# Reordering TensorE's work around the first two slot tiles of an expert layer

**Profile.** How to read it: one execution, slowest core, us unless ns; L and a number is a source line. 1 busy time by engine, 2 the same in 40 slices (tenths; PEclk the granted TensorE clock), 3 DMA queues, 4 the chain that set the end, 5 groups by cost and what they waited for, 6 DMA issues and landing times.

```text
span 229.0 us, 6348 instructions
## 1 busy us (share of the span) xinstructions
PE 211.3 (92%) x2123; PEld 176.6 (77%) x2123; DVE 150.3 (66%) x504; ACT 141.0 (62%) x440; POOL 129.9 (57%) x268
## 2 busy tenths in 40 slices
PE   6789999999999999999987887997999999999980
PEld 6567778778777776867864874796999999999870
DVE  2789769778686877858768587933445565555702
ACT  2488897888899888879875446651224444444300
POOL 2665474566647554561526733947777777773312
PEclk9999999999999999999999999799999999999996
DMA  6888134070411910000000004402212211121053
GB/s 182 291 280 306 63 67 168 0 232 0 161 74 27 337 54 3 1 4 0 4 3 0 1 3 116 71 3 47 58 49 46 58 40 51 45 35 35 2 186 93
DMA packets 12817, 18.30 MB, mean 80 GB/s; under 512 B 1903, under 2 KB 8435, under 8 KB 12786
## 3 DMA queue, kind: packets, MB, share of 16 engines
q1 hardware_dynamic: 10946, 14.77, 20.4%
q0 software_dynamic: 1408, 2.58, 5.1%
q10 hardware_dynamic: 432, 0.54, 0.7%
HBM read 14.20 MB, written 4.01 MB: 80 GB/s over the span
## 4 chain that ended last, share of the span: by engine, by line
PE 79%; DMA 6%; DVE 6%; POOL 3%; issue 2%; ACT 1%; POOLq 1%; SPq 0%; DVEq 0%
PE bank L1041 17%; PE bank L845 12%; PE bank L835 10%; PE bank L817 8%; PE bank L877 8%; PE bank L1052 8%; PE bank L819 6%; DMA pt_sb<-planes 2%; PE bank L1010 2%; PE bank L854 2%; DMA vec_sb<-vectors 2%; DMA slot_sb<-table,slot_row 1%; PE bank L1028 1%; DMA planes<-y_sb,y_row 1%; DVE neg_max L1201 1%
## 5 line engine op out<-in xcount | busy, mean ns | idle before, releaser
L669 ACT ACTIVATE p_sb<-bank,neg_max 128x257 f32<-128x257 f32 x128 | 59.1, 475 | 16.0 <-DVE neg_max L1201 16.0
L1201 DVE TENSOR_REDUCE neg_max<-bank 128x1 f32<-128x257 f32 x128 | 46.7, 418 | 6.4 <-PE bank L835 6.0
L678 ACT ACTIVATE pt_sb<-bank 128x512 f32<-128x512 f32 x64 | 35.0, 612 | 0.6 <-PE bank L845 0.6
L508 POOL TENSOR_TENSOR o_half<-o_masked 128x64 f32<-128x64 f32 x32 | 10.2, 320 | 44.1 <-DVE o_masked L1230 44.1
L845 PE MATMUL bank<-ident,p_sb 128*128 128x128 f32 x256 | 33.2, 273 | 0.0
L1041 PE MATMUL bank<-slot_ft,w_now 128*128 128x128 f32 x240 | 30.9, 276 | 0.0
L1041 PEld LDWEIGHTS bank<-slot_ft,w_now 128*128 128x128 f32 x240 | 29.1, 192 | 0.3 <-issue 0.3
L845 PEld LDWEIGHTS bank<-ident,p_sb 128*128 128x128 f32 x256 | 29.0, 141 | 0.3 <-issue 0.3
L745 ACT ACTIVATE slot_ft<-bank 128x128 f32<-128x128 f32 x23 | 6.4, 278 | 35.9 <-PE bank L1028 33.1
L567 POOL DMA_INDIRECT slot_sb<-table,slot_row x23 | 22.8, 991 | 9.6 <-issue 5.8
L587 POOL DMA_INDIRECT planes<-y_sb,y_row x21 | 21.5, 1023 | 11.4 <-DVE y_sb L1472 5.8
(11 more groups left out here) (212 smaller groups left out, 359.0 us busy)
## 6 DMA issues: line engine op xcount, KB each, us to landing
w_sb<-w SPq DMA_DIRECT2D x8, 512.0 KB, 4.8
ctx_sb<-ctx_keys SPq DMA_DIRECT2D x7, 512.0 KB, 4.3
wo_sb<-wo SPq DMA_DIRECT2D x8, 256.0 KB, 5.3
planes<-zero_rows SPq DMA_DIRECT2D x2, 512.0 KB, 6.8
pt_sb<-planes SPq DMA_DIRECT2D x4, 256.0 KB, 4.7
table<-rows_tok SPq DMA_DIRECT2D x4, 195.0 KB
out<-norm_tok SPq DMA_DIRECT2D x2, 256.0 KB, 2.4
x_tok<-x SPq DMA_DIRECT2D x1, 448.0 KB, 4.9
```

Source lines behind the costliest of these rows:

```text
L669: act.activation(p_sb[b % 2][:, g, :], s_bank[g][:, 0:SKV], ACT.Exp, bias=neg_max[b % 2][:, g:g + 1], accum_out=sum_last[:, 0, b, g:g + 1] ...
L678: act.activation(pt_sb[b % 2][:, t, :], pt_bank[t][:], ACT.Copy).then_inc((pt0_ready, pt1_ready)[t], 1)
L1201: dve.tensor_reduce(neg_max[b % 2][:, g:g + 1], s_bank[g][:, 0:SKV], AX.X, ALU.max, negate=True).then_inc(max_ready, 1)
```

**Starting point.**

- time, median of 3 runs: 232.37 us (231.4 to 232.68)
- the profiled execution's own time: 230.8 us
- its span in the trace: 229.0 us
- TensorE busy (PE): 211.3 us, 92%
- VectorE busy (DVE): 150.3 us, 66%
- ScalarE busy (ACT): 141.0 us, 62%
- GpSimd busy (POOL): 129.9 us, 57%
- chain that ended last, share on PE: 79%

**Task.**

```python
def _L0_ffn_ref(inputs, gate_kernel, w0, w1, wo):     # E = 8, TOPK = 2, D = 128, F = 512
    gate_logits = jnp.einsum('bsd,de->bse', inputs, gate_kernel)
    weights, selected_experts = jax.lax.top_k(gate_logits, TOPK)
    weights = jax.nn.softmax(weights)
    flat_sel = jnp.ravel(selected_experts)
    sort_idx = jnp.argsort(flat_sel)
    sorted_hidden = jnp.take(jnp.repeat(inputs_2d, TOPK, axis=0), sort_idx, axis=0)
    ...
    layer_1 = _gmm(sorted_hidden, w0, onehot)
    layer_2 = _gmm(sorted_hidden, w1, onehot)
    layer_3 = _gmm(silu(layer_1) * layer_2, wo, onehot)
    combined = jnp.take(layer_3, jnp.argsort(sort_idx), axis=0) * jnp.ravel(weights)[:, None]
    return jnp.sum(combined.reshape(-1, TOPK, D), axis=1)

x = x + _L0_ffn_ref(_layernorm(x), gate_kernel, w0, w1, wo)
```

**Modification.**

`keep_sum(1)` moves from behind the rank products to ahead of them. Of tile 1's eight one-hots GpSimd made four; it now makes one, and VectorE makes the other three with one instruction behind the slot one-hots. TensorE takes tile 1's products in another order, and behind the naming products instead of ahead of them. For tiles 2 and 3, the turn of the gathered rows comes ahead of the output product of the tile before.

```diff
             pool.wait_ge(early_rank_ready, 1)
             for s in range(EARLY):
-                for t in range(HT):
+                for t in range(HT if s == 0 else 1):
                     pool.tensor_scalar(late_at[s][:, t, :], far_slot_nos[:], early_rank[:, t, s:s + 1], None, ALU.is_equal
                                        ).then_inc(pool_at_ready[s], 1)
...
             keep_sum(0)
+            keep_sum(1)
             pe.wait_ge(chosen_ready, 1)
...
             last.then_inc(ranks_done, 1)
-            keep_sum(1)
-            def early_features(s):
-                for n in range(NT):
-                    ready, t = ((pool_at_ready, act_at_ready)[n % 2], n // 2 + HT * (n % 2))
-                    pe.wait_ge(ready[s], n // 2 + 1)
-                    last = pe.matmul((bank[3], bank[1])[s][:, 0:128], rows_tok[:, t, 0, 0:D], late_at[s][:, t, :],
-                                     start=(n == 0), stop=(n == NT - 1))
+            def early_product(s, t, start, stop):
+                return pe.matmul((bank[3], bank[1])[s][:, 0:128], rows_tok[:, t, 0, 0:D], late_at[s][:, t, :],
+                                 start=start, stop=stop)
+            def early_features_0():
+                for t in range(HT):
+                    pe.wait_ge(pool_at_ready[0], t + 1)
+                    early_product(0, t, t == 0, False)
+                    pe.wait_ge(act_at_ready[0], t + 1)
+                    last = early_product(0, HT + t, False, t == HT - 1)
+                last.then_inc(slot_turned, 1)
+            def early_features_1():
+                pe.wait_ge(pool_at_ready[1], 1)
+                early_product(1, 0, True, False)
+                for t in range(HT):
+                    pe.wait_ge(act_at_ready[1], t + 1)
+                    early_product(1, HT + t, False, False)
+                pe.wait_ge(dve_at_ready, 1)
+                for t in range(1, HT):
+                    last = early_product(1, t, False, t == HT - 1)
                 last.then_inc(slot_turned, 1)
...
-            early_features(0)
+            early_features_0()
             half_hidden(0, 0)
             half_hidden(0, 1)
-            early_features(1)
             name_slots()
+            early_features_1()
             for s in range(1, SLOT_TILES):
...
                 half_hidden(s, 1)
+                if s <= EARLY:
+                    turn_slots(s + 1)
                 if s == 1:
                     pe.wait_ge(slot_row_ready, 1)
                 project(s - 1)
-                if s <= EARLY:
-                    turn_slots(s + 1)
...
                                   slot_in_tile[:, c, :].unsqueeze(2).to_broadcast(at_all), ALU.is_equal).then_inc(at_slot_ready, 1)
+            few = [128, HT - 1, 128]
+            dve.tensor_tensor(late_at[1][:, 1:HT, :], far_slot_nos[:].unsqueeze(1).to_broadcast(few),
+                              early_rank[:, 1:HT, 1:2].to_broadcast(few), ALU.is_equal).then_inc(dve_at_ready, 1)
             dve.wait_ge(slot_row_done, 1)
```

More of the change, by code:

```diff
@@ L261, in build @@
         pool_at_ready, act_at_ready = ([sem(f"{name}{n}") for n in range(EARLY)] for name in ("pool_at_ready", "act_at_ready"))
+        dve_at_ready = sem("dve_at_ready")
         block = stack.enter_context(nc.Block())
```

**After the run.** Change in run time: -1.2%.

The changed kernel takes 228.88 us (median of 4 runs, 228.28 to 229.65) against 232.40 (4 runs, 231.4 to 232.68): a recorded ratio of 0.9875, 95% interval 0.9836 to 0.9913. On 232.4 us that is 2.9 us less, between 2.0 and 3.8; the two medians by themselves lie 3.5 us apart, inside that interval. Ratios and intervals here leave out the executions that the record counts as slow, never more than one of ten. The profiled execution took 228.28 us, with a span of 226.4 us, 2.6 less than before.

A forecast was written before the change was run, and what follows sets the result against it. The prediction took TensorE to bound the chain where the change acts and the slot tiles after it; 0.7 + 1.8 + 0.1 = 2.6 us, less 0.2, gave 2.4 us: 230.0 us, between 228.9 and 231.7, faster 0.83.

The forecast's parts named there:

- TensorE bounds the slot tiles: After the first gather: slot tiles are bound by TensorE, so a lead won before should reach the end; no size.
- The naming ahead takes 1.79 us off the way to the gather: Before the first gather: naming products ahead of tile 1's features take 1.79 us off, counted as 1.8 us.
- The turns ahead hide ScalarE's copy: At tile 2: turning ahead of the output product hides the copy and keeps the gather's lead; 0.1 us net.
- The residual product gives 0.7 us although the clock still falls: Around the ranks: moving the 1.91 us product into TensorE's nearly empty stretch gains 0.7 us; clock probably still falls afterwards.
- VectorE's three one-hots delay the gather by 0.2 us: Behind the slot one-hots: three new one-hots, estimated 0.6 us, run mostly beside the naming products; 0.2 us subtracted for the insertion.
- The clock stays at 0.50 while the one-hots feed TensorE slowly: Tiles 0 and 1, features and hidden products: half clock doubles some 7 us, about 235 us; slower given 0.05.

The follow-up runs named there:

- idle product: Kernel before plus one 128x512 product into a free bank, result unread, ahead of the wait for the ranks' input; stretch 70.76 us, ratio 0.9971 (0.9939 to 1.0004).

**Why the prediction was right.**

The main cause of the gain is that the naming products run ahead of tile 1's feature products, together with the turns ahead of the output products, which let TensorE use the gathers (the loads of the sorted rows) that come earlier. With the naming alone put back the first gather started 1.79 us later and the stretch from the rank products to the last output product grew by 1.80 us, from 68.73 to 70.53, of 2.65 us that the whole change had won there (71.38 to 68.73). With the turns alone put back it grew by 0.96 us. The two overlap: an early gather and an early turn are worth 2.0 us together, the difference between the old order at full clock (70.76 us, with an idle product ahead of the ranks) and the changed kernel. The stretches, each from one trace, give the whole gain in steps: 71.38 to 70.76 without the fallen clock (0.62), 69.69 with the naming ahead and the turns still behind (1.07, of which the one-hots that moved to VectorE are worth 0.05 at most), and 68.73 with the turns ahead too (0.96).

The steps of the prediction, in short words, and what the runs showed:

- TensorE bounds the slot tiles, so a lead won here reaches the end: right. The lead was 2.59 us at tile 3 and 2.64 us at the last output product.
- The naming ahead takes 1.79 us off the way to the gather: right, putting it back moved the gather by 1.79 us. But the sum counts this as 1.8 us of time, and without the turns only 1.07 us arrived: in the old order TensorE waited 0.67 us for the gather and its turn, begun from standstill, then held the chain for 0.34 us instead of 0.12, and an earlier gather alone could take away little more than these 0.9 us.
- The turns ahead hide ScalarE's copy and keep the gather's lead from being lost, 0.1 us net: the mechanism was right and the size was not. Taking them out of the changed kernel cost 0.96 us. In the old order they gained nothing (70.80 against 70.76 us), since TensorE then waited 1.93 us for the gather ahead of a ready output product. The sum still came out because the two errors cancel: the naming was counted 0.7 us too high and the turns 0.9 us too low, together 1.9 us predicted and 2.0 measured. That is in part luck.
- The residual product gives 0.7 us although the clock still falls: the size was near and the reason was wrong. In the traced execution tile 0's features ended 0.83 us earlier with the clock at 1.00 all through. The residual product had been in the way only because it ran at half clock, 1.91 us; at full clock it takes 0.96 us and ends before the first one-hots. One execution of the old order, with the turns alone ahead, kept its clock and lost nothing to the product. On the whole stretch the term was 0.62 us, both where the idle product was added to the old order and where the residual product alone was put back. Over many executions it may be smaller: in 4 with the product put back the time ratio was 0.9867 (0.9814 to 0.992) against the change's 0.9875, too wide to show 0.3% or to exclude it.
- VectorE's three one-hots delay the gather by 0.2 us: wrong, they delay nothing. They end 0.27 us before `slot_row` can be computed. With GpSimd making them the stretch was 68.78 us, 0.05 more. They took 0.54 us, where the prediction had estimated 0.6; by length alone the row it names would have given 0.44.
- The clock stays at 0.50 while the one-hots feed TensorE slowly, about 235 us, the way to the other side: not seen in any of the four traces with the residual product moved. In the changed kernel TensorE idled from 143.37 to 144.44 us and the clock stayed at 1.00. (Its price doesn't add up: 7 us doubled would give about 237 us.)

Of the four terms (0.7, 1.8, 0.1 and -0.2 us) the first was near, with a wrong reason; the naming was put 0.7 us too high, the turns 0.9 too low, and a loss of 0.2 was counted that isn't there. Their sum, 2.4 us, came near the 2.65 us of the stretch and the 2.9 (2.0 to 3.8) of the ratio. What stays open is how often the clock falls behind the ranks in the old order. It did in the trace of the kernel before and in the one with the residual product put back, and didn't in the one with the turns alone; the idle product's kernel and the four traces with the residual product ahead of the ranks showed no fall. Three traces with the gap are too few for a rate. The mean granted clock that is on record for every execution, though without the place of a fall, says more: on average it was 0.985 and 0.986 in 25 and 19 executions of the kernel before, 0.982 and 0.988 in 10 and 4 of the two other kernels with the gap, and 0.989 to 0.994 in the five kernels without it (0.989 in 10 with the idle product). The one fall traced in the kernel before took the mean of the ten microseconds from 140 to 150 from 1.00 to 0.83, which is 0.007 of its whole span; by these numbers the idle product's lead of 0.004 would be a fall in more than half of the executions of the old order. That is an estimate: the clock at the start and end of the kernel varies too, and isn't taken out.

**What to carry to other kernels.**

Where an engine's stream holds both a producer for a slow transfer and work that nobody else waits for, put the producer first, and then look at the first consumer of the transfer: if other ready work can cover what follows it, take the consumer ahead of that work, but only once the transfer lands in time, since TensorE, which takes its stream in order, otherwise waits with ready work behind it (1.93 us here). The value of such a pair isn't the sum of its parts: here the earlier turns alone gave nothing and cost 0.96 us when they were missing, and the earlier naming gave 1.07 us without them and 1.80 with them. And for differences under 1% compare the stretch between two fixed events of the traces beside the times, since elsewhere the executions differed by more than a part of the change was worth.

**What the runs showed of the hardware.**

The same gap doesn't always bring the clock down. With TensorE nearly idle for 0.95 us ahead of the rank products, the granted clock fell from 1.00 to 0.50 in two executions and stayed at 1.00 in a third whose program up to there is that of the kernel before. The Trainium skill, in "TensorE: Matmul & The Clock Gate", section "What's actually happening", says that the gate's monitor runs free of the kernel's start, so that the point of a change varies between executions; these three agree with that as far as they go: they show that the fall comes or stays away with the same program, and not at which point it comes. The start of the kernel varies as well: over the first 40 us the mean clock was 1.00 in the changed kernel's trace and 0.96 in that of the turns alone (the clock is the third number from the end):

```profile
0.00:40.00 40.00, 36.04 (x345) 28.67 (x345) 29.11 (x95) 28.06 (x95) 21.43 (x74) 1.00 0.59 194
```

```profile
0.00:40.00 40.00, 35.76 (x335) 28.31 (x336) 28.04 (x92) 26.93 (x89) 21.32 (x74) 0.96 0.57 194
```

In the kernel before, GpSimd's four one-hots of tile 0 took 2.49 us, 0.62 each, and one of tile 1's took 2.70 us, while VectorE wrote the slot one-hots (2.35 us from 146.68). Timeline, GpSimd:

```profile
146.72 2.70 POOL L575 TENSOR_SCALAR late_at<-far_slot_nos,early_rank 128x128 f32<-128x128 f32 x1
```

It stood for about 2.1 us more than its 0.62, nearly the whole time of VectorE's two instructions, which themselves took the same 2.35 us with GpSimd beside them as in the changed kernel, where GpSimd had nothing left to do. The Trainium skill, in "SBUF — State Buffer", section "SBUF: two separate sides", says that a VectorE operation with two inputs from SBUF and a GpSimd operation that reads SBUF exclude each other for the whole instruction; the 2.70 us agree.
